# Adapter projections by pairs of samples, second copies of adapter rows by DMA, and a new order of the work at the head

### Which function is being tuned?

```python
# x: (8, 128, 512)   W_gate, W_up: (1376, 512)   W_down: (512, 1376)
# A_*: (1, 16, 16, in)   B_*: (1, 16, out, 16)   lora_indices: (8,)
def lora_add(base, inp, A, B):
    Ab = A[layer_idx][lora_indices]
    Bb = B[layer_idx][lora_indices]
    t = jnp.einsum('bri,bni->bnr', Ab, inp)
    return base + jnp.einsum('bor,bnr->bno', Bb, t) * SCALE
gate = lora_add(jnp.einsum('bnh,fh->bnf', x, W_gate), x, A_gate, B_gate)
up = lora_add(jnp.einsum('bnh,fh->bnf', x, W_up), x, A_up, B_up)
act = jax.nn.silu(gate) * up
down = lora_add(jnp.einsum('bnf,hf->bnh', act, W_down), act, A_down, B_down)
...
x = x + _L0_ffn_ref(down, ...)                                   # int8 weights, dequantized
x = x + _L1_ffn_ref(_L1_cond_ref(x, itok_B_0_7, ...), ...)       # two layers with top-2 experts of rank 16
```

### What was edited?

`t_gu` now runs over one pair of samples at a time, with 256 tokens as columns. The stationary operand for a pair holds the pair's high rows and its low rows (128 columns in all), so that one matmul gives high x high and low x high in different partitions of the bank, and a second one with the high rows alone adds high x low: two matmuls of 256 columns in place of three of 512 for half the tokens. The partial sums in partitions 64 to 127 are copied by ScalarE (`low_t`) and added to those in 0 to 63 by VectorE, which masks the sum in one pass. The second high copy of the rows of `BGU` and of `RGU`, which ScalarE made in a pass of its own, is now a copy by DMA from GpSimd's queue (`copy_b`, `copy_r`), and the products wait for it. The splits of A are one pass for each sample. The order of ScalarE's, VectorE's and TensorE's work in the first three blocks is changed.

```diff
         ad_raw = at("ad_raw", 198.5, [P, B, FC, RANK])
         ADN = ring("ADN", 204, 4, [P, 2, HS * RANK], F32R, 0.5)
-        TM = ring("TM", 206, HALVES, [PAIR, 4, QT], F32, 8)
+        TM = ring("TM", 206, HALVES, [2 * PAIR, TOK], F32, 2)
+        TB = ring("TB", 210, HALVES, [2 * PAIR, TOK], F32, 4)
         TDM = at("TDM", 206, [P, TOK])
...
         a_raw = at("a_raw", 70.5, [P, B, 2 * KD, RANK])
-        AH = at("AH", 74.5, [P, HALVES, 2 * KD, HS, RANK], F32R)
-        AL = at("AL", 78.5, [P, HALVES, 2 * KD, HS, RANK], F32R)
+        AX = at("AX", 74.5, [P, KD, PAIRS, 2, 2, 2, RANK], F32R)
...
+        def b_first(c):
+            return 2 * PAIR * (c % 2)
+
+        def a_tile(b, which):
+            return AX[:, :, b // 2, which, :, b % 2, :]
+
+        def a_of(b):
+            return a_raw[:, b].rearrange("p (k g) r -> p k g r", g=2)
+
...
+            def copy_b(c):
+                pool.wait_ge(b_hi, c + 1)
+                r, other = b_first(c), 2 * PAIR - b_first(c)
+                pool.dma_start(BGU[c % 2][other:other + PAIR], BGU[c % 2][r:r + PAIR]).then_inc(b_copy[c % 2], 16)
+
+            def copy_r(h):
+                for g in range(2):
+                    pool.wait_ge(r_hi, 2 * h + g + 1)
+                    r, other = g * PAIR, PAIR - g * PAIR
+                    pool.dma_start(RGU[other:other + PAIR, h, 2 * g:2 * g + 2], RGU[r:r + PAIR, h, 2 * g:2 * g + 2]).then_inc(r_copy[h], 16)
+
+            copy_b(0)
+            copy_r(0)
+            copy_b(1)
+            copy_r(1)
+            for c in range(2, FC):
+                copy_b(c)
+
...
@@ -331,7 +358,8 @@
 
             def split_a(h):
                 act.wait_ge(a_in[h], 16 * HS)
-                high(AH[:, h].rearrange("p k b r -> p b k r"), a_raw[:, h * HS:(h + 1) * HS]).then_inc(a_hi, 1)
+                for b in range(h * HS, h * HS + HS):
+                    high(a_tile(b, 0), a_of(b)).then_inc(a_hi, 1)
 
             def split_w(c):
                 act.wait_ge(w1_in if c == 1 else w_in, 16 if c == 1 else 16 * (c - 1))
@@ -350,14 +378,18 @@
                 act.wait_ge(b_in[c % 2], 16 * B * (c // 2 + 1))
                 if c >= 2:
                     act.wait_ge(gate_done[1], c - 1)
-                rows = b_raw[PAIR * (c % 2):PAIR * (c % 2) + PAIR]
-                high(BGU[c % 2][PAIR:2 * PAIR], rows)
-                high(BGU[c % 2][0:PAIR], rows).then_inc(b_hi, 1)
+                r = b_first(c)
+                high(BGU[c % 2][r:r + PAIR], b_raw[r:r + PAIR]).then_inc(b_hi, 1)
+
+            def low_t(h):
+                act.wait_ge(t_done, h + 1)
+                high(TB[h][:, :], TGU[h][2 * PAIR:4 * PAIR, :]).then_inc(t_low, 1)
 
             def rhs_gu(h):
-                act.wait_ge(t_masked, 4 * h + 4)
-                high(RGU[0:PAIR, h], TM[h][:, :, :]).then_inc(r_hi, 1)
-                high(RGU[2 * PAIR:3 * PAIR, h], TM[h][:, :, :]).then_inc(r_copy, 1)
+                act.wait_ge(t_masked, h + 1)
+                for g in range(2):
+                    r = slice(g * PAIR, g * PAIR + PAIR)
+                    high(RGU[r, h, 2 * g:2 * g + 2], TM[h][r, :]).then_inc(r_hi, 1)
 
             def split_t(t):
...
@@ -447,28 +478,30 @@
             split_x(6)
             split_x(7)
             split_a(1)
+            split_t(T1)
+            low_t(0)
             split_b(0)
             rhs_gu(0)
+            low_t(1)
             split_b(1)
             rhs_gu(1)
             silu(0, 0)
             silu(1, 0)
-            split_t(T1)
+            split_t(T2)
             silu(0, 1)
             split_w(2)
-            split_t(T2)
+            split_b(2)
             split_t(T3)
-            split_t(T4)
-            split_b(2)
-            split_act0(0)
-            split_wd(0)
             silu(1, 1)
             split_w(3)
-            split_act0(1)
-            split_wd(1)
             silu(2, 0)
             split_s(3)
             split_b(3)
+            split_act0(0)
+            split_wd(0)
+            split_t(T4)
+            split_act0(1)
+            split_wd(1)
...
@@ -595,9 +628,9 @@
                 rest(PL[:, k, half(h)], XF[:, k, half(h)], PH[:, k, half(h)]).then_inc(x_lo, 1)
 
             def split_a(h):
-                dve.wait_ge(a_hi, h + 1)
-                rest(AL[:, h].rearrange("p k b r -> p b k r"), a_raw[:, h * HS:(h + 1) * HS],
-                     AH[:, h].rearrange("p k b r -> p b k r")).then_inc(a_lo, 1)
+                for b in range(h * HS, h * HS + HS):
@@ -623,21 +656,23 @@
 
             def split_b(c):
                 dve.wait_ge(b_hi, c + 1)
-                r = PAIR * (c % 2)
-                rest(BGU[c % 2][2 * PAIR:3 * PAIR], b_raw[r:r + PAIR], BGU[c % 2][r:r + PAIR]).then_inc(b_lo, 1)
+                r = b_first(c)
+                rest(BGU[c % 2][PAIR:2 * PAIR], b_raw[r:r + PAIR], BGU[c % 2][r:r + PAIR]).then_inc(b_lo, 1)
 
             def mask_t(h):
-                dve.wait_ge(t_done, h + 1)
-                for q in range(4):
-                    p, r = q % 2, slice(q * PAIR, q * PAIR + PAIR)
-                    nc.vector.tensor_tensor(TM[h][:, q, :].rearrange("p (b n) -> p b n", b=2),
-                                            TGU[h][r, p * QT:(p + 1) * QT].rearrange("p (b n) -> p b n", b=2),
-                                            pair_mask[r, 2 * p:2 * p + 2].unsqueeze(2).to_broadcast([PAIR, 2, P]), ALU.mult).then_inc(t_masked, 1)
+                dve.wait_ge(t_low, h + 1)
+                nc.vector.tensor_tensor(TB[h][:, :], TGU[h][0:2 * PAIR, :], TB[h][:, :], ALU.add).then_inc(t_sum, 1)
+                dve.wait_ge(t_sum, h + 1)
+                nc.vector.tensor_tensor(TM[h][:, :].rearrange("p (u b n) -> p u b n", u=2, b=2), TB[h][:, :].rearrange("p (u b n) -> p u b n", u=2, b=2),
+                                        pair_mask[0:2 * PAIR].rearrange("p (u b) -> p u b", u=2).unsqueeze(3).to_broadcast([2 * PAIR, 2, 2, P]),
+                                        ALU.mult).then_inc(t_masked, 1)
 
             def rhs_gu(h):
-                dve.wait_ge(t_masked, 4 * h + 4)
-                dve.wait_ge(r_hi, h + 1)
-                rest(RGU[PAIR:2 * PAIR, h], TM[h][:, :, :], RGU[0:PAIR, h]).then_inc(r_lo, 1)
+                dve.wait_ge(t_masked, h + 1)
+                for g in range(2):
+                    r = slice(g * PAIR, g * PAIR + PAIR)
+                    dve.wait_ge(r_hi, 2 * h + g + 1)
+                    rest(RGU[2 * PAIR:3 * PAIR, h, 2 * g:2 * g + 2], TM[h][r, :].rearrange("p (u n) -> p u n", u=2), RGU[r, h, 2 * g:2 * g + 2]).then_inc(r_lo, 1)
 
             def sum_t(t):
                 k01, k23 = XF[:, 0:2], XF[:, 2:4]
...
@@ -722,28 +757,28 @@
             mask_t(1)
             split_b(1)
             rhs_gu(1)
+            sum_t(T2)
             act_plain(0, 0)
             act_plain(1, 0)
-            sum_t(T2)
             split_t(T1)
             act_plain(0, 1)
             split_w(2)
             sum_t(T3)
-            sum_t(T4)
+            split_b(2)
             split_t(T2)
-            split_t(T3)
-            split_t(T4)
-            split_b(2)
-            split_act0(0)
-            split_wd(0)
             act_plain(1, 1)
             sum_w(3)
             split_w(3)
-            split_act0(1)
-            split_wd(1)
             act_plain(2, 0)
             split_s(3)
             split_b(3)
+            split_act0(0)
+            split_wd(0)
+            sum_t(T4)
+            split_t(T3)
+            split_t(T4)
+            split_act0(1)
+            split_wd(1)
...
@@ -925,11 +960,14 @@
                 return [t[par][:, s, k * P:(k + 1) * P] for t in (WSH, WSL)]
 
             def t_gu(h):
-                pe.wait_ge(a_lo, h + 1)
+                pe.wait_ge(a_lo, HS * (h + 1))
                 pe.wait_ge(x_lo, (h + 1) * KD)
-                for k in range(KD):
-                    cols = [t[:, h, 2 * k:2 * k + 2].rearrange("p g b r -> p (g b r)") for t in (AH, AL)]
-                    last = product(TGU[h][:, :], cols[0], cols[1], PH[:, k, half(h)], PL[:, k, half(h)], k == 0, k == KD - 1)
+                for p in range(2):
+                    cols, toks = slice(p * QT, (p + 1) * QT), slice(h * TOK + p * QT, h * TOK + (p + 1) * QT)
+                    for k in range(KD):
+                        both = AX[:, k, 2 * h + p].rearrange("p l g s r -> p (l g s r)")
+                        nc.tensor.matmul(TGU[h][:, cols], both, PH[:, k, toks], start=(k == 0), stop=(k == KD - 1), skip_group_check=True)
+                        last = nc.tensor.matmul(TGU[h][0:2 * PAIR, cols], both[:, 0:2 * PAIR], PL[:, k, toks], start=False, stop=(k == KD - 1), skip_group_check=True)
                 last.then_inc(t_done, 1)
 
...
@@ -947,8 +985,9 @@
 
             def plain_lora(c, h):
                 pe.wait_ge(b_lo, c + 1)
-                pe.wait_ge(r_lo, h + 1)
-                pe.wait_ge(r_copy, h + 1)
+                pe.wait_ge(b_copy[c % 2], 16 * (c // 2 + 1))
+                pe.wait_ge(r_lo, 2 * h + 2)
```

(28 more changed lines are left out.)

### Where does the old version spend its time?

The page is one execution under the profiler, slowest core; times in us unless marked ns, Lnnn a source line. Parts: engine busy times, 40 slices in busy tenths (PEclk is TensorE's granted clock), DMA queues, the critical chain, the costliest instruction groups (busy, mean ns, idle before and its releaser), DMA issues.

```text
span 310.3 us, 4084 instructions
## 1 busy us (share of the span) xinstructions
PE 304.4 (98%) x1370; PEld 246.9 (80%) x1370; DVE 191.3 (62%) x379; ACT 147.8 (48%) x245; POOL 4.9 (2%) x13
## 2 busy tenths in 40 slices
PE   8999989999999999999999999999999999999995
PEld 6888868888888888888888878888877868778784
DVE  1588998646658575865656667935546464453444
ACT  4568696716476756666554545722234330400100
POOL 2400000000000000000000000000000000000000
PEclk9999999999999999999999999999999999999999
DMA  6825413422120303121024623114000000000303
GB/s 190 277 55 174 139 42 121 112 75 76 44 101 18 104 16 110 27 86 35 0 80 172 241 117 91 48 25 180 0 0 3 0 0 0 2 0 0 135 2 135
DMA packets 13142, 23.54 MB, mean 76 GB/s; under 512 B 2850, under 2 KB 6306, under 8 KB 12738
## 3 DMA queue, kind: packets, MB, share of 16 engines
q1 hardware_dynamic: 12722, 22.13, 21.6%
q0 software_dynamic: 400, 1.16, 1.3%
HBM read 21.18 MB, written 2.10 MB: 75 GB/s over the span
## 4 chain that ended last, share of the span: by engine, by line
PE 91%; DVE 5%; ACT 2%; issue 1%; POOL 0%; DVEq 0%; ACTq 0%; POOLq 0%
PE bank L920 26%; PE bank L921 25%; PE bank L922 25%; PE bank L937 3%; PE bank L1017 2%; PE bank L984 2%; PE bank L983 2%; DVE TXL L590 1%; ACT RGU L322 1%; PE bank L1150 1%; PE bank L1151 1%; DVE XF L913 1%; DVE TF L653 1%; ACT BGU L322 1%; PE bank L1029 1%
## 5 line engine op out<-in xcount | busy, mean ns | idle before, releaser
L920 PE MATMUL bank<-PH,WSH 128*128 128x512 f32 x88 | 34.6, 393 | 0.0
L921 PE MATMUL bank<-PL,WSH 128*128 128x512 f32 x88 | 34.5, 392 | 0.0
L922 PE MATMUL bank<-PH,WSL 128*128 128x512 f32 x88 | 34.3, 389 | 0.0
L920 PE MATMUL bank<-PH,LH 128*128 128x512 f32 x80 | 31.6, 395 | 0.0
L922 PE MATMUL bank<-PH,LL 128*128 128x512 f32 x80 | 31.2, 389 | 0.0
L921 PE MATMUL bank<-PL,LH 128*128 128x512 f32 x80 | 31.1, 389 | 0.0
L920 PE MATMUL bank<-TXH,WSH 128*128 128x512 f32 x64 | 25.0, 391 | 0.0
L921 PE MATMUL bank<-TXL,WSH 128*128 128x512 f32 x64 | 25.0, 391 | 0.0
L922 PE MATMUL bank<-TXH,WSL 128*128 128x512 f32 x64 | 24.9, 389 | 0.0
L322 ACT ACTIVATE BGU<-b_raw 32x1024 fp32r<-32x1024 f32 x22 | 23.4, 1062 | 1.6 <-DMA b_raw<-in_b_gu 1.2
L590 DVE TENSOR_TENSOR BGU<-b_raw,BGU 32x1024 fp32r<-32x1024 f32 x11 | 13.4, 1217 | 10.4 <-ACT BGU L322 10.2
(11 more groups left out here) (172 smaller groups left out, 652.3 us busy)
## 6 DMA issues: line engine op xcount, KB each, us to landing
wd_raw<-in_w_dn SPq DMA_DIRECT2D x22, 256.0 KB, 2.7
w_raw<-in_w_gu SPq DMA_DIRECT2D x9, 512.0 KB, 3.4
l_raw<-in_l_w SPq DMA_DIRECT2D x2, 1536.0 KB, 6.3
out_t<-XF SPq DMA_DIRECT2D x8, 256.0 KB, 2.1
b_raw<-in_b_gu SPq DMA_DIRECT2D x88, 16.0 KB, 1.6
XF<-in_x SPq DMA_DIRECT2D x4, 256.0 KB, 5.2
XF<-in_x POOLq DMA_DIRECT2D x4, 256.0 KB, 4.8
q_sc<-in_q_scale SPq DMA_DIRECT2D x1, 1024.0 KB, 4.8
```

The lines of the kernel that those rows point to most:

```text
L920: nc.tensor.matmul(bank, wh, mh, start=start, stop=False, skip_group_check=True)
L921: nc.tensor.matmul(bank, wh, ml, start=False, stop=False, skip_group_check=True)
L922: return nc.tensor.matmul(bank, wl, mh, start=False, stop=stop, skip_group_check=True)
```

### How fast was the old version?

| what | before |
|---|---|
| time, median of 3 runs | 312.0 us (311.75 to 312.12) |
| the profiled execution's own time | 312.08 us |
| span of the profile | 310.3 us |
| TensorE (PE) busy | 304.4 us, 98%, 1370 matmuls |
| VectorE (DVE) busy | 191.3 us, 62% |
| ScalarE (ACT) busy | 147.8 us, 48% |
| GpSimd (POOL) busy | 4.9 us, 2% |
| granted TensorE clock | 1.0 |
| chain of waits that ended last | PE 91%, DVE 5%, ACT 2%, issue 1% |

### What happened to the run time?

Change in run time: +1.6%.

The changed kernel takes 317.4 us, median of 6 runs (314.37 to 318.64), where the kernel before takes 312.1 us (311.75 to 312.37): the ratio is 1.0158, with a 95% interval from 1.0113 to 1.0204. It is slower by 5.2 us, and its executions scatter over 4.3 us where those of before stay within 0.6 us. The lowest time came at a mean granted clock of 0.998, the highest at 0.988. The profiled execution took 318.14 us and has a span of 316.4 us.

What follows compares the result with a forecast made beforehand. The prediction took TensorE, busy 98% of the span, to bound the kernel. It summed 312.0 - 2.9 (projections and third block's wait) + 1.0 (chain and copies) + 0.2 (late splits) = 310.3 us, range 308.8 to 312.3 us.

Steps and rivals of the forecast that it cites:

- Projections take 1.6 us less of TensorE: At the head, 32 matmuls of 256 columns replace 24 of 512 and should take 3.84 us: 1.6 us less.
- The third block's wait of 1.28 us goes: The third block's adapter product waited 1.28 us for VectorE's split of adapter rows; sorted by due time, this wait goes.
- The longer chain and the copies cost 1.0 us: Before the first adapter product: operands ready about 28 us, TensorE at 27.4; with the second block's copies, 1.0 us lost.
- The late splits cost 0.2 us: VectorE splits the first down-projection weights later; loads queued behind them may cost the first long block 0.2 us.
- The strongest way to the other side: Head copies by GpSimd take 5 us or more each, delaying sorted work; 4 us stalls give 313.1 us; chance 0.13.

### Why was the prediction wrong?

**The main cause of the measured outcome** is that TensorE stands idle at the head until the adapter operands have come by DMA, and that its clock halves behind this idle time. In the profiled execution of the changed kernel TensorE waited 2.07 us at its first adapter product until a copy of 64 KB, issued at 25.79 us, landed 3.7 us later, and 0.32 us at the second one; its clock was at 1.2 GHz from about 29.8 to 36.4 us. Together this cost 5.8 us between 27.4 and 36.9 us: 2.2 and 0.3 us for the waits and 3.3 us for the clock. With the copies alone put into the kernel before, the time went from 312.0 to 315.4 us. With eight unused matmuls in the first wait, the clock stayed full in the profiled execution, where 1.8 us came back. With the eight loads that crowd the copies moved away, the time went from 317.4 to 314.9 us. The second cause is the new order behind the third block: two waits of 1.42 and 1.40 us, which cost 3.4 us. With the late work moved back both were gone. Of these two causes the prediction had 1.0 and 0.2 us.

**Projections take 1.6 us less of TensorE: right in size, not kept as a gain.** They went from 5.44 to 3.73 us. But put alone into the kernel before, without any copy by DMA, they made it slower, 313.5 us against 312.1: TensorE came earlier, waited 0.93, 0.33 and 0.73 us for the adapter operands, and lost more than it had saved. The prediction did set a longer chain against this gain, but put its price, with that of the copies, at 1.0 us. A share of 98% busy over the whole span does not say what TensorE waits for at the head.

**The third block's wait of 1.28 us goes: right.** The product started without a wait, worth 1.4 us by the starts, and did so also in the run at full clock, with the eight loads moved away.

**The longer chain and the copies cost 1.0 us: the step that failed most, 5.8 us measured.** The prediction had TensorE arrive at 27.4 us, which it did, the first product start at about 28, and some 0.4 us for the second block's copy, whose wait was 0.32 us. Three things made up the rest.

The chain: the prediction counted 24.5 us for the end of the second rounding, and it was 25.5. ScalarE's timeline, changed kernel:

```profile
21.00 1.06 ACT L349 ACTIVATE TXH<-TF 128x1024 fp32r<-128x1024 f32 x1 [1.95 <-DVE TF L688]
22.08 0.60 ACT L349 ACTIVATE TB<-bank 64x512 f32<-64x512 f32 x1
...
24.21 1.29 ACT L349 ACTIVATE RGU<-TM 32x512 fp32r<-32x512 f32 x2 [0.59 <-DVE TM L666]
```

The split of T1, one of the summed inputs, stands ahead of the copy of the low part on ScalarE. It could start only at 21.00 us, when VectorE had made its sum, so that the copy of the low part began 2.1 us after the end of the first projection and not 1.4. The other 0.3 us is spread over the sum, the mask and the roundings. ScalarE's split of the first block's adapter rows, which runs in between, cost nothing here: ScalarE waited 0.59 us for the mask behind it.

The copies: the prediction gave 3 to 4 us for them, from one row of 2.6 us, and they were done 4.0 us after the second rounding, the top of that; the last one alone took 3.7, since the DMA engines had no gap from 24 to 30 us. With the loads moved away, copies of the same size took 3.0 us in one run and 1.9 in another. By the Trainium skill, page "DMA: Bandwidth & Descriptors", section "Anatomy of one DMA — SWDGE (gpsimd) path", such a DMA takes about 2.0 us and its bytes at 436 GB/s, which makes an estimate of 2.15 us for 64 KB: the copy of 1.9 us, with the DMA engines 0.43 busy, agrees to 0.3 us, and that of 3.7 us, with them fully busy, took 1.5 us more.

The clock: it was no term of the sum at all. The prediction took a wait to cost its own length, as the one of 1.28 us in the kernel before does, where the clock stays full. Here 3.3 us came on top: 1.0 us in the eight short matmuls of the two adapter products and 2.2 us in the twelve behind them, which started 0.43 us apart.

**The late splits cost 0.2 us: the mechanism was named, the size was 3.4 us.** The prediction saw that the load of the fifth block's weights would stand behind the first down-projection split. It did not follow it through two in-order queues: SyncE needs 4.4 us only to issue the eight small loads ahead of that one, and ScalarE stands 4.04 us before these weights with a snapshot for TensorE behind them. The other wait, for the start values of the fourth block's bank, which ScalarE writes only behind the split of the summed input T4, it had not seen. With the late work moved back both are gone, and the stretch from the first product of the summed inputs to the first router product is 3.1 us shorter.

**The strongest way to the other side** had the direction, but not the mechanism. It gave 313.1 us if copies of 5 us or more each in a row delayed the head and pushed the sorted work behind its due times. The first product's copies took 3.5 and 3.7 us and overlapped, the late waits came from the order itself (they were still 1.42 and 1.12 us in the run whose head had lost nothing, and gone with the late work moved back), and the clock was missing there as well. It had 13 chances in 100.

**What stays open.** With the late work back and the loads moved away the kernel takes 313.0 us, still 1.0 above before. The changed kernel without copies by DMA, with ScalarE's second passes back, was not run. So how much of the loss at the head is due to the copies, and how much to the new order of TensorE, is only bounded: VectorE's split of the second block's rows, which ended at 29.54 us, would have left a wait of about 1.7 us without them, and whether the clock falls behind that is not shown. A form in which TensorE has useful work in front of it until its operands are there was not tried either, so whether the 3 us of the two gains can be kept is not shown.

### What carries over to other kernels?

Before counting a saving on the busiest engine, write down for the next thing it waits for when that is ready: a shorter step in front of a chain that is as long as before, or longer, only turns into waiting. A copy by DMA that replaces a pass of 1 us on a half-idle engine is dearer than the pass when a product waits for it, and dearest where loads fill the DMA engines; take it where its result is due blocks later. Add to a wait of TensorE of about 2 us what a slower clock may take behind it (3.3 us here), and follow a work item that is moved later through every in-order queue behind it, that of the loads as well.

### What did the runs show of the hardware that I had not expected?

- The clock fell to half right behind a wait of 2.07 us in a dense stream of matmuls, and behind one of 1.98 us in the kernel before with the copies. In the run with the late work moved back it stayed full behind a wait of 2.50 us and fell after a second one of 1.17 us, and in another run it fell after waits of 0.36 and 1.46 us, each pair with only four short matmuls between. It stayed full after waits of 1.28 and 0.26 us, and after one of 1.28 us. So the length of one wait does not tell whether the clock falls.
- It differs between executions of one kernel: the changed kernel took 314.4 us at a mean clock of 0.998 and 318.6 us at 0.988. A kernel with such waits scatters more (4.3 us against 0.6).
- The same copy takes a different time in each kernel: that of the second block's rows, 128 KB, took 3.3 us in the changed kernel, 4.2 with the first wait filled, 4.3 with the late work moved back, and 2.3 and 2.5 with the adapter loads moved away. With the first wait filled this took back part of the gain: of the expected 3 us only 1.2 to 1.8 came.
- Issuing eight loads of 16 KB took SyncE 4.4 us, 0.55 us for each, though one of them is on its way for only 1.7 us: the queue's own time sets when the load behind them starts.
- The profile put the wait of the first product down to VectorE's split in two kernels and to the DMA copy in four others. In the changed kernel the two ended within 0.1 us of each other, and only the run with the adapter loads moved away, in which the product started before the split had ended, told them apart.
